# Cross-attention on one core: the reciprocal and the division of a pair's sums in other chunks of VectorE's program

## The chip, the cores and the metric

One core of one Trainium2 chip runs the whole program in one launch. The metric is device time in microseconds (us), median of 3 runs. Five engines work side by side, each in the order of its own program, and wait for one another by semaphores: TensorE (PE in the profile, its weight loads PEld), VectorE (DVE), ScalarE (ACT), GpSimd (POOL) and SyncE (SP), which issues the transfers.

## The reference

A block of three layers on x (4 x 256 x 256): cross-attention to a context of 4096 rows, a gated recurrence, a mixture of experts. The change lies in the first, which is, cut down:

```
h, d = 16, 64
q = layernorm(x) @ Wq ; k = context @ Wk ; v = context @ Wv     # 16 heads of 64
sim  = einsum('bhid,bhjd->bhij', q, k) * d ** -0.5
attn = softmax(sim, axis=-1)                                   # over 4096 keys
out  = einsum('bhij,bhjd->bhid', attn, v)
x    = x + out.reshape(b, n, h * d) @ Wo + bo
```

The softmax is divided out late: the kernel sums exp(sim - max) times v and exp(sim - max) itself, and divides one by the other once for each head.

## The kernel before

Attention takes the first five sixths of the time. It works on **pairs** of heads, 32 in all (4 batches of 16 heads), numbered p = 0 to 31. Two pairs make a quad, the unit in which each engine's program is written (`quad`, in which t counts 16 steps, `pi` is the pair within the quad and `s` the step within the pair). A step is one **chunk** of 512 of the 4096 keys; a pair has 8 chunks, s = 0 to 7. In a chunk:

- TensorE computes the scores of the chunk in two halves (L345), sums exp times values (L353), and does the **job** of the step: it projects a later chunk's keys (K job, L308) or values (V job, L319). The table `JOBS` says which. The job of the last chunk (s = 7) is a K job in even pairs and a V job in odd ones; that of the fifth chunk (s = 4) is a V job in even pairs and a K job in odd ones.
- Before a pair begins, the largest score of each of its rows is estimated from 16 **guesses** (L337), that TensorE makes during the pair before, two or so a chunk, all into the same two banks of PSUM. VectorE reduces each to its maxima (`chunk_max`, L688), and the next guess waits for that. `ROUNDS[s]` says where: chunk 3 has guesses 5 and 6, chunk 4 has 7, 8 (in the middle of its job) and 9. At the pair's end `negate_max` (L692) makes the row maxima, ScalarE spreads them on a diagonal (L544), and TensorE turns that into a row (`row_max`, L358).
- ScalarE writes ("seeds") that row into the banks of the scores (L549), where TensorE's scores are added to it, and takes the exponential (L613). GpSimd adds the exponentials up (L865), and folds the total at the pair's end (L870).
- VectorE **drains** the job (`drain`): copies a V job's result to SBUF (L673), or subtracts ScalarE's rounded copy from a K job's result (L669). TensorE's next job, and the next pair's first scores, wait for it.

The sums of pair p - 1 come late, within pair p: TensorE adds them over the partitions behind chunk 2 (L363), VectorE copies them to `Otn` at the head of chunk 3 (`copy_l`, L706), takes the reciprocal in place (`invert_l`, L710) and multiplies the weighted sum `Ou` by it (`divide`, L716). Nobody reads the product until the head of pair p + 1: there TensorE does, in this order, `row_max`, the projection of the next queries (L299), the output projection of that product (`project_out`, L368, which waits for `ot_ready` and for the drain of the last chunk's job), the scores of chunk 0 and then the job of chunk 0. This job waits for `x_added`, since it writes the bank of the output projection, which VectorE's `add_rows` (L723) reads. On VectorE the head of a pair is: copy of the weighted sum (L702), the two parts of the queries (L696, L698), a copy of the row of maxima out of PSUM (L788, which waits for both seeds of chunk 0), `add_rows`, and a second copy of the row into a score bank (L793, which waits for the exponentials of chunk 0; the scores of chunk 1 wait for it).

In the last quad of each of the first three batches (pairs 6 and 7, 14 and 15, 22 and 23) the next batch's context is refreshed; ScalarE and VectorE then have one more instruction in some chunks (L537, L665), and ScalarE's last one stands ahead of the seeds of the quad's second pair.

Of the kernel before, what the change touches and what calls it, by code (L numbers as in the profile page):

```python
# [20 lines left out]
NC = KEYS // CH  # L21
# [6 lines left out]
def cross_attention(nc, nb, top, d):  # L28
# [4 lines left out]
    with ctx:  # L33
# [113 lines left out]
        def has_job(t, final):  # L147
            return not (final and t >= NEXT_QUAD)
# [513 lines left out]
        def _(dve):  # L662
            def context_lo(j, src):
                k = slice(j * CH, j * CH + CH)
                dve.tensor_tensor(C[:, 3:6, k], src, C[:, 0:3, k].bitcast(F32), ALU.subtract).then_inc(cready, 1)  # L665
# [9 lines left out]
            def drain(it, job, banks):  # L675
                for side in range(2):
                    if job[0] == "K":
                        dve.wait_ge(k_hi, 2 * k_num(it, job) + side + 1)
                        keys_lo(job[1] % 2, job[2], side, banks[side])
                    else:  # L680
                        if side == 0:
                            dve.wait_ge(v_ps, v_num(it, job) + 1)
                        copy_v(job[1] % 8, side, banks[side])

            def chunk_max(pair, n):
                dve.wait_ge(g_ps, 16 * pair + n + 1)
                c, t = CHUNK[n // 2], n % 2
                dve.tensor_reduce(amx[:, :, t, c], psG, AX.X, ALU.max).then_inc(g_max, 1)  # L688

            def negate_max(pair):  # L690
                dve.wait_ge(g_max, 16 * pair + 16)
                dve.tensor_reduce(nmx[:, :], amx[:, :, :, :].rearrange("p h t c -> p (h t) c"), AX.X, ALU.max, negate=True).then_inc(m_ready, 1)  # L692

            def split_q(slot, pair):
                dve.wait_ge(q_ps, pair + 1)
                dve.tensor_scalar(qh[:, slot, :], psQ, float(DH) ** -0.5, None, ALU.mult).then_inc(q_hi, 1)  # L696
                dve.wait_ge(q_hi, pair + 1)
                dve.scalar_tensor_tensor(out=ql[:, slot, :], in0=psQ, scalar=float(DH) ** -0.5, in1=qh[:, slot, :].bitcast(F32),  # L698
                                         op0=ALU.mult, op1=ALU.subtract).then_inc(q_ready, 1)

            def copy_o():
                dve.tensor_copy(Ou[:, :], psO).then_inc(o_sb, 1)  # L702

            def copy_l(pair):
                dve.wait_ge(l_ps, pair)
                dve.tensor_copy(Otn[:, :], psL).then_inc(l_sb, 1)  # L706

            def invert_l(pair):
                dve.wait_ge(l_sb, pair)
                dve.reciprocal(Otn[:, :], Otn[:, :]).then_inc(rl_ready, 1)  # L710

            def divide(pair):

                dve.wait_ge(rl_ready, pair)
                dve.wait_ge(o_sb, pair)
                dve.tensor_tensor(Otn[:, :], Ou[:, :], Otn[:, :], ALU.mult).then_inc(ot_ready, 1)  # L716

            def add_rows(slot, pair):
                dve.wait_ge(out_ps, pair + 1)
                if pair:  # L720
                    dve.wait_ge(x_added, pair)
                rows = x1[:, bass.ds(slot * RT, RT), :].rearrange("p o n -> p (o n)")
                dve.tensor_tensor(rows, psX, rows, ALU.add).then_inc(x_added, 1)  # L723
# [50 lines left out]
            def quad(it, b, g, last, final):  # L774
                for t in range(PER):
                    pi, s = t // NC, t % NC
                    p, T = it * 2 + pi, it * PER + t
                    more = not (final and pi == 1)
                    if s == 0:
                        if p:  # L780
                            dve.wait_ge(pv_done, T + 2)
                            if p > 1:
                                dve.wait_ge(ot_ready, p - 1)
                            copy_o()
                        if more:
                            split_q(1 - pi, p + 1)
                        dve.wait_ge(seeded, 2 * T + 2)
                        dve.tensor_copy(NM[:, :, :].rearrange("p h n -> p (h n)"), psN).then_inc(nm_sb, 1)  # L788
                        if p > 1:
                            add_rows((p - 2) // NC, p - 2)  # L790
                        dve.wait_ge(p_ready, 2 * T + 2)
                        dve.wait_ge(nm_sb, p + 1)
                        dve.tensor_copy(ps[:, score_bank(t, 1) + 1, :].rearrange("p (k n) -> p k n", k=2),  # L793
                                        NM[:, 1:2, :].to_broadcast([P, 2, ROWS])).then_inc(seeded_h1, 1)
                    if s == 3 and p:
                        copy_l(p)
                    if more:
                        for n in ROUNDS[s][0:3]:
                            if n is not None:
                                chunk_max(p + 1, n)  # L800
                        if s == NC - 1:
                            negate_max(p + 1)
                    if s == NC - 1 and p:
                        invert_l(p)
                    if has_job(t, final):
                        drain(it, JOBS[t], [low_bank(t), psB])
                    if s == NC - 1 and p:
                        divide(p)
                    if more and ROUNDS[s][3] is not None:
                        chunk_max(p + 1, ROUNDS[s][3])  # L810
                    if last and t - 1 in REFRESH:
                        j = REFRESH[t - 1]
                        dve.wait_ge(chi, b * 4 + 4 + j + 1)
                        context_lo(j, craw[:, :, :])

            loops(quad)
            dve.wait_ge(pv_done, PAIRS * NC + 2)
            dve.wait_ge(ot_ready, PAIRS - 1)
# [1050 lines left out]
```

## Time and profile before

| | before |
|---|---|
| median of 3 runs | 2157.14 us (2156.6 to 2158.4) |
| the profiled execution | 2159.99 us |
| its span on the core | 2158.2 us |
| TensorE busy | 2030.0 us (94%) |
| VectorE busy | 1453.8 us (67%) |
| ScalarE busy | 1310.5 us (61%) |
| GpSimd busy | 1440.0 us (67%) |

The span is the time from the first to the last instruction on the core; the execution's time has 1.8 us more around it. Matmuls overlap in the pipeline and their ends are modelled, so that a busy TensorE is not one that never waits: where it matters, starts are compared with starts.

### The profile page before, as it was taken

The page shows a single profiled execution, that of the slowest core. Times are in us where ns is not written, and L with a number is a line of the kernel's source. Part 1 is how long each engine was busy: PE and PEld are TensorE (multiplying, and loading weights), DVE is VectorE, ACT ScalarE, POOL GpSimd, SP SyncE. Part 2 cuts the span into 40 slices and gives each one's busy share as a digit, 9 for nine tenths or more (in the row PEclk, how much of TensorE's full clock was granted, in tenths as well). Part 3 has the DMA queues.
Part 4 walks back from the last instruction along what each step waited for, and adds up shares of the span by engine and source line. Part 5 has one row for each costly group of instructions (what it writes and reads, how often), then busy time and mean ns, then how long its engine had stood idle before and what let it go on. Part 6 is the DMA issues. An engine that isn't in the chain of part 4 may idle for free. (4 is left out here: it accounts for less than half of the span.)

```text
span 2158.2 us, 47291 instructions
## 1 busy us (share of the span) xinstructions
PE 2030.0 (94%) x19694; PEld 1488.0 (69%) x19694; DVE 1453.8 (67%) x1819; ACT 1310.5 (61%) x1586; POOL 1440.0 (67%) x685
## 2 busy tenths in 40 slices
PE   5899999999999999999999999999999976779998
PEld 4677777767777777777777777777777743335466
DVE  5666666766666667666666676666666626987757
ACT  4576767676767676767676767676767662011333
POOL 3577777767777777677777777777777783633227
PEclk8999999999999999999999999999999998889999
DMA  8110101110101011101010121010010003003222
GB/s 212 30 26 14 29 20 37 45 46 14 29 14 28 22 35 47 43 14 28 15 27 24 32 50 40 16 26 26 17 28 4 4 4 150 0 9 101 86 58 70
DMA packets 45762, 82.13 MB, mean 38 GB/s; under 512 B 7120, under 2 KB 29008, under 8 KB 44912
## 3 DMA queue, kind: packets, MB, share of 16 engines
q1 hardware_dynamic: 45552, 79.10, 13.3%
q8 instruction: 160, 2.62, 0.5%
q14 instruction: 50, 0.41, 0.1%
HBM read 74.03 MB, written 5.05 MB: 37 GB/s over the span
## 5 line engine op out<-in xcount | busy, mean ns | idle before, releaser
L865 POOL TENSOR_TENSOR acc<-acc,PR 128x1024 f32<-128x1024 f32 x480 | 1154.9, 2406 | 332.6 <-ACT PR L613 292.1
L688 DVE TENSOR_REDUCE amx<-ps 128x2 f32<-128x1024 f32 x512 | 626.6, 1224 | 393.1 <-PE ps L337 393.1
L613 ACT ACTIVATE PR<-ps 128x1024 f32<-128x1024 f32 x512 | 518.6, 1019 | 219.5 <-PE ps L345 214.4
L549 ACT ACTIVATE ps<-NM 128x1024 f32<-128x1024 f32 x416 | 427.2, 1028 | 189.5 <-DVE V L673 144.9
L353 PE MATMUL ps<-PR,V 128*64 128x256 f32 x4096 | 500.8, 386 | 6.0 <-ACT PR L613 6.0
L353 PEld LDWEIGHTS ps<-PR,V 128*64 128x64 f32 x4096 | 271.0, 137 | 168.9 <-issue 30.0
L345 PE MATMUL ps<-qh,KH 64*128 64x256 f32 x2048 | 328.3, 309 | 17.2 <-ACT ps L549 14.5
L319 PE MATMUL ps<-wv,C 64*128 64x256 f32 x4608 | 315.5, 281 | 0.3 <-DVE wv L752 0.3
L308 PE MATMUL ps<-C,wk 64*128 64x512 f32 x2304 | 309.9, 396 | 4.3 <-DVE C L665 3.9
L319 PEld LDWEIGHTS ps<-wv,C 64*128 64x128 f32 x4608 | 305.7, 187 | 9.7 <-DVE wv L752 0.7
L345 PE MATMUL ps<-ql,KH 64*128 64x256 f32 x2048 | 300.0, 279 | 0.0
L345 PE MATMUL ps<-qh,KL 64*128 64x256 f32 x2048 | 299.8, 279 | 0.0
L345 PEld LDWEIGHTS ps<-qh,KH 64*128 64x128 f32 x2048 | 204.4, 186 | 119.7 <-issue 114.7
L308 PEld LDWEIGHTS ps<-C,wk 64*128 64x128 f32 x2304 | 223.6, 189 | 37.0 <-issue 4.8
L337 PE MATMUL ps<-KH,qh 64*128 64x512 f32 x1024 | 219.3, 418 | 19.8 <-DVE amx L688 13.0
L345 PEld LDWEIGHTS ps<-ql,KH 64*128 64x128 f32 x2048 | 205.4, 187 | 4.4
L669 DVE TENSOR_TENSOR KL<-ps,KH 128x512 fp32r<-128x512 f32 x256 | 164.5, 684 | 62.1 <-ACT KH L540 62.1
L345 PEld LDWEIGHTS ps<-qh,KL 64*128 64x128 f32 x2048 | 205.0, 186 | 0.0
L1736 POOL TENSOR_TENSOR qm<-M,qr 128x512 f32<-128x512 f32 x64 | 81.6, 1275 | 125.8 <-DVE M L1504 123.6
L540 ACT ACTIVATE KH<-ps 128x512 fp32r<-128x512 f32 x256 | 138.5, 593 | 39.7 <-PE ps L308 36.1
L673 DVE COPY V<-ps 128x512 f32<-128x512 f32 x248 | 158.1, 679 | 5.5 <-PE ps L319 5.5
L337 PEld LDWEIGHTS ps<-KH,qh 64*128 64x128 f32 x1024 | 100.2, 187 | 72.5 <-issue 42.6
(197 smaller groups left out, 1737.6 us busy)
## 6 DMA issues: line engine op xcount, KB each, us to landing
wk<-wk_split SPq DMA_DIRECT2D x62, 192.0 KB, 3.2
wv<-wv_split SPq DMA_DIRECT2D x30, 384.0 KB, 5.2
bc<-wm_rows SPq DMA_DIRECT2D x32, 256.0 KB, 4.2
craw<-in_ctx SPq DMA_DIRECT2D x30, 256.0 KB, 4.0
we<-in_we SPq DMA_DIRECT2D x10, 768.0 KB, 4.5
wq<-in_wq SPq DMA_DIRECT2D x32, 128.0 KB, 3.0
wo<-in_wo SPq DMA_DIRECT2D x64, 64.0 KB, 2.2
craw<-in_ctx SPq DMA_DIRECT2D x30, 128.0 KB, 3.9
```

The lines of the kernel that those rows point to most:

```text
L308: mm = pe.matmul(out, wk[half(h), slot, 3 * w + t, :], C[half(h), 3 * c + t, j * CH:j * CH + CH], start=(i == 0), stop=(i == len(PARTS) - 1))
L319: mm = pe.matmul(out[:, k * 256:k * 256 + 256], C[half(h), 3 * c + t, keys], wv[half(h), 3 * w + t, :], start=(i == 0 and k == 0), stop=(i ...
L337: mm = pe.matmul(ps[:, 4 + h, :], qh[half(h), slot, t * P:t * P + P], KH[half(h), slot, c, :], start=True, stop=True)
L345: mm = pe.matmul(ps[:, first_bank + h, k * ROWS:k * ROWS + ROWS], keys_of[half(h), slot, c, keys], q[half(h), slot, :], start=False, stop= ...
L353: mm = pe.matmul(psO[half(h), :], V[:, c * KT + 2 * hf + k, hd * DH:hd * DH + DH], PR[:, slot, h, k, :], start=(first and hf == 0 and k == ...
L540: act.activation(KH[:, slot, j + 4 * side, :], bank, ACT.Copy).then_inc(k_hi, 1)
L549: act.activation(ps[:, first_bank:first_bank + 2, :].rearrange("p h (k n) -> p h k n", k=2), row.unsqueeze(2).to_broadcast([P, 2, 2, ROWS] ...
L613: act.activation(PR[:, pr_slot(t, hf), :, :, :].rearrange("p h k n -> p (h k n)"), ps[:, bank:bank + 2, :].rearrange("p h n -> p (h n)"), ...
L669: dve.tensor_tensor(KL[:, slot, c, :], bank, KH[:, slot, c, :].bitcast(F32), ALU.subtract).then_inc(k_lo, 1)
L673: dve.tensor_copy(V[:, k:k + 2, :].rearrange("p a n -> p (a n)"), bank).then_inc(v_sb, 1)
L688: dve.tensor_reduce(amx[:, :, t, c], psG, AX.X, ALU.max).then_inc(g_max, 1)
L865: pool.tensor_tensor(flat(acc[:, :, :, :]), flat(acc[:, :, :, :]), flat(PR[:, pr_slot(t, hf), :, :, :]), ALU.add).then_inc(acc_done, 1)
```

## The change

The reciprocal and the division of the sums of pair p - 1 leave the last chunk of pair p. The reciprocal now stands in chunk 3 behind the drain of that chunk's job, the division in chunk 4 behind the drain of that chunk's job, ahead of the maxima of guess 9. The instructions are the same and as many. The two behind the loop, for the last pair, stay.

```
-                    if s == NC - 1 and p:
-                        invert_l(p)
                     if has_job(t, final):
                         drain(it, JOBS[t], [low_bank(t), psB])
-                    if s == NC - 1 and p:
+                    if s == 3 and p:
+                        invert_l(p)
+                    if s == 4 and p:
                         divide(p)
                     if more and ROUNDS[s][3] is not None:
                         chunk_max(p + 1, ROUNDS[s][3])
```

VectorE at the end of an even pair before: the maxima of guesses 14 and 15 (L688), their negation (L692), the reciprocal, the drain of the K job (L669), the division, and the head of the next pair (L702 on).

```order
L688 TENSOR_REDUCE amx<-ps 128x2 x2
L692 TENSOR_REDUCE nmx<-amx 128x4
L710 RECIPROCAL Otn<-Otn 128x256
L669 TENSOR_TENSOR KL<-ps,KH 128x512 x2
L716 TENSOR_TENSOR Otn<-Ou,Otn 128x256
L702 COPY Ou<-ps 128x256
L696 TENSOR_SCALAR qh<-ps 128x256
```

The same place in the changed kernel:

```order
L688 TENSOR_REDUCE amx<-ps 128x2 x2
L692 TENSOR_REDUCE nmx<-amx 128x4
L669 TENSOR_TENSOR KL<-ps,KH 128x512 x2
L702 COPY Ou<-ps 128x256
L696 TENSOR_SCALAR qh<-ps 128x256
```

The drain follows the negated maxima directly, and the head of the next pair follows the drain.

VectorE in chunks 3 and 4 of an even pair before: the copy of the sums (L706), the maxima of guesses 5 and 6, the drain of chunk 3 (L669), the maxima of 7 and 8, the drain of chunk 4 (L673), the maxima of 9 (and of 10 and 11, which are chunk 5).

```order
L706 COPY Otn<-ps 128x256
L688 TENSOR_REDUCE amx<-ps 128x2 x2
L669 TENSOR_TENSOR KL<-ps,KH 128x512 x2
L688 TENSOR_REDUCE amx<-ps 128x2 x2
L673 COPY V<-ps 128x512 x2
L688 TENSOR_REDUCE amx<-ps 128x2 x3
```

The same place in the changed kernel:

```order
L706 COPY Otn<-ps 128x256
L688 TENSOR_REDUCE amx<-ps 128x2 x2
L669 TENSOR_TENSOR KL<-ps,KH 128x512 x2
L710 RECIPROCAL Otn<-Otn 128x256
L688 TENSOR_REDUCE amx<-ps 128x2 x2
L673 COPY V<-ps 128x512 x2
L716 TENSOR_TENSOR Otn<-Ou,Otn 128x256
L688 TENSOR_REDUCE amx<-ps 128x2 x3
```

The reciprocal stands ahead of the maxima of guess 7, the division ahead of those of guess 9. The order of the other engines does not change.

## Rows read from the trace of the kernel before

**Rows 1.** Windows, attention: length, busy PE, PEld, DVE, ACT, POOL, clock, DMA.
```profile
150.00:1750.00 1600.00, 1568.13 (x17274) 1204.24 (x17270) 1077.44 (x1253) 1123.47 (x1335) 1174.13 (x509) 1.00 0.10 26
```

**Rows 2.** PE's waits, 200 to 1700 us: total, times, longest.
```profile
PE ps L345 <- ACT ps L549: 12.9, 12, 2.3
PE ps L368 <- DVE Otn L716: 6.6, 11, 0.9
```

**Rows 3.** Timeline of DVE, from pair 16 to 17: start, length, xcount, [idle before].
```profile
983.00 1.74 DVE L710 RECIPROCAL Otn<-Otn 128x256 f32<-128x256 f32 x1
984.91 1.29 DVE L669 TENSOR_TENSOR KL<-ps,KH 128x512 fp32r<-128x512 f32 x2 [0.17 <-ACT KH L540]
986.12 1.22 DVE L716 TENSOR_TENSOR Otn<-Ou,Otn 128x256 f32<-128x256 f32 x1
...
988.57 0.68 DVE L788 COPY NM<-ps 128x512 f32<-128x512 f32 x1
989.17 0.68 DVE L723 TENSOR_TENSOR x<-ps,x 128x512 f32<-128x512 f32 x1
991.45 0.69 DVE L793 COPY ps<-NM 128x512 f32<-128x512 f32 x1 [1.60 <-ACT PR L613]
```

**Rows 4.** Timeline of PEld, head of pair 17.
```profile
985.55 0.85 PEld L299 LDWEIGHTS ps<-xnT_sb,wq 128*128 128x128 f32 x4
987.39 0.73 PEld L368 LDWEIGHTS ps<-wo,Otn 128*128 128x128 f32 x4 [0.98 <-DVE Otn L716]
...
989.96 1.95 PEld L308 LDWEIGHTS ps<-C,wk 64*128 64x128 f32 x18
992.26 0.21 PEld L345 LDWEIGHTS ps<-qh,KH 64*128 64x128 f32 x2 [0.35 <-issue]
```

**Rows 5.** Timeline of ACT, heads of pairs 16 and 17, the two seeds.
```profile
933.46 1.93 ACT L549 ACTIVATE ps<-ps 128x1024 f32<-128x1024 f32 x2 [1.61 <-PE ps L358]
...
985.99 1.93 ACT L549 ACTIVATE ps<-ps 128x1024 f32<-128x1024 f32 x2 [0.62 <-PE ps L358]
```

**Rows 6.** Timeline of DVE, head of pair 16.
```profile
936.03 0.68 DVE L723 TENSOR_TENSOR x<-ps,x 128x512 f32<-128x512 f32 x1
```

**Rows 7.** Timeline of DVE, chunk 4 of pairs 15 and 16: maxima 7; 7, 9.
```profile
909.04 1.23 DVE L688 TENSOR_REDUCE amx<-ps 128x2 f32<-128x1024 f32 x1 [1.08 <-PE ps L337]
...
961.67 1.23 DVE L688 TENSOR_REDUCE amx<-ps 128x2 f32<-128x1024 f32 x1 [1.13 <-PE ps L337]
...
965.98 1.21 DVE L688 TENSOR_REDUCE amx<-ps 128x2 f32<-128x1024 f32 x1
```

**Rows 8.** Timeline of PE, chunk 4 of pair 15: K job around guess 8.
```profile
909.55 1.08 PE L308 MATMUL ps<-C,wk 64*128 64x512 f32 x8
910.47 0.40 PE L337 MATMUL ps<-KH,qh 64*128 64x512 f32 x2
910.70 1.30 PE L308 MATMUL ps<-C,wk 64*128 64x512 f32 x10
912.05 0.38 PE L345 MATMUL ps<-qh,KH 64*128 64x256 f32 x2
```

**Rows 9.** Timeline of PE, chunk 4 of pair 16: V job around guess 8; guess 10.
```profile
962.18 1.13 PE L319 MATMUL ps<-wv,C 64*128 64x256 f32 x16
963.14 0.40 PE L337 MATMUL ps<-KH,qh 64*128 64x512 f32 x2
963.37 1.37 PE L319 MATMUL ps<-wv,C 64*128 64x256 f32 x20
964.68 0.39 PE L345 MATMUL ps<-qh,KH 64*128 64x256 f32 x2
...
968.51 0.40 PE L337 MATMUL ps<-KH,qh 64*128 64x512 f32 x2
```

**Rows 10.** Timeline of POOL: chunk 4 of pair 16, end of pair 16.
```profile
962.02 4.93 POOL L865 TENSOR_TENSOR acc<-acc,PR 128x1024 f32<-128x1024 f32 x2 [1.27 <-ACT PR L613]
...
985.79 1.27 POOL L870 TENSOR_TENSOR accf<-acc 128x512 f32<-128x512 f32 x1
```

## The prediction

> **What bounds the kernel now.** I read the windows first, then the waits of TensorE, then the timelines of each engine at the two places that the change touches: the head of a pair, which the two instructions leave, and the fifth chunk (s = 4), which they enter. In attention TensorE is busy 1568 of 1600 us at full clock (1.00) [rows 1]: it is the bound, and an edit on VectorE counts only as far as it shortens or makes a wait of TensorE. The list of waits names two that matter [rows 2]: TensorE's output projection waits for the division, 6.6 us in 11 places, 0.6 us each; its scores wait for ScalarE's seeds, 12.9 us in 12 places with up to 2.3 us in one, which are the refreshed quads. Because matmul ends are modelled, shorter waits do not show as idle time; I find them by comparing starts.
>
> **What leaves the head of a pair.** Take the head of pair 17, behind a K job. VectorE runs the reciprocal (1.74 us), the drain, which ends at 984.91 + 1.29 = 986.20, and the division, which ends at 986.12 + 1.22 = 987.34 [rows 3]. TensorE's loads for the output projection start at 987.39, after 0.98 us of idle time for the division; the loads ahead of them ended at 985.55 + 0.85 = 986.40 [rows 4]. The reciprocal itself hides: the drain behind it waited 0.17 us more for ScalarE, so the drain stays where it is. What goes is the wait for the division: the loads could start at 986.41, 0.98 us earlier, since the drain is done at 986.20.
>
> Next in line is the job of the chunk, at 989.96 [rows 4]. It waits for `add_rows`, which ends at 989.17 + 0.68 = 989.85, 0.11 before. `add_rows` stands behind the copy of the row of maxima (988.57), and this waits for both seeds, which end at 985.99 + 1.93 = 987.92 [rows 5]. The seeds hang on the row of maxima, not on the division, and don't move. So the copy can start at 987.95 in place of 988.57, and everything behind it comes 0.62 us earlier: that, not 0.98, is the gain at the job. Behind the job, the scores of chunk 1 start at 992.26, 0.12 after the second copy into a score bank (991.45 + 0.69 = 992.14) [rows 3, 4]. That copy hangs on the exponentials of chunk 0, whose scores move by the whole 0.98, so it no longer binds; 18 matmuls of the job need 18 x 0.115 = 2.07 us by the rate of rows 8 (8 in 0.92) where 992.26 - 989.96 = 2.30 stand now. That is 0 to 0.23 more; I take the middle, 0.12. **Gain 0.74 us a head behind a K job.** There are 15 such heads with a moved division (pairs 3, 5, ... 31); in three (7, 15, 23) ScalarE's refresh makes the seeds late, and the 2.3 us waits say that they bind, so nothing is gained; the last has no job, and I count it at nothing too. 11 x 0.74 = 8.1 us (11 is also the number of waits in rows 2). Bounds: 11 x 0.62 = 6.8 and 11 x 0.98 = 10.8.
>
> The heads behind a V job gain nothing. In pair 16 the seeds end at 933.46 + 1.93 = 935.39 [rows 5], and `add_rows` starts at 936.03 [rows 6], 0.64 behind; the copy between them takes 0.60 (988.57 to 989.17 [rows 3]). It hangs on the seeds already, as it will in pair 17 after the change, and the job hangs on it.
>
> **What enters chunks 3 and 4.** The reciprocal comes between the drain of chunk 3 and the maxima of guess 7. Before them VectorE idles 1.08 us in pair 15 (odd) and 1.13 in pair 16 (even), waiting for the guess [rows 7]. An instruction here starts 0.08 before the recorded end of the one ahead (drain 986.20, division 986.12 [rows 3]), so the reciprocal takes 1.74 - 0.08 = 1.66 from a start 0.08 early: the maxima of 7 start 1.58 behind the drain, later by 0.50 (odd) and 0.45 (even). Guess 8, in the middle of the job, needs them. They end at 909.04 + 1.23 = 910.27 and 961.67 + 1.23 = 962.90; guess 8 starts at 910.47 and 963.14 [rows 8, 9], so 0.20 and 0.24 behind. How near it can follow: a load that waits starts 0.05 behind its releaser (987.34, 987.39 [rows 3, 4]), and its matmul I put one step of 0.12 behind that, 0.17 together. That leaves a slack of 0.03 and 0.07, and guess 8 starts later by 0.47 and 0.38.
>
> Not all of it is lost. Behind the job come the scores of chunk 5, which wait for a seed. In pair 15, 8 matmuls of the job take 0.92 us, so that the 10 behind guess 8 need 1.15, but the scores start 1.35 behind their start: 0.20 of hidden waiting [rows 8]. In pair 16, 16 take 0.96, so 20 need 1.20, and 1.31 pass: 0.11 [rows 9]. That seed follows exponentials whose scores TensorE has issued ahead of guess 8, so it does not move, and the delay shrinks to 0.27 in either. **Loss 0.27 us a pair**, in the 30 pairs (1 to 30) that still make guesses: 30 x 0.27 = 8.1 us. Bounds: with no slack and no absorption 15 x 0.50 + 15 x 0.45 = 14.3; with a lag of 0.05 alone, 15 x (0.50 - 0.15 - 0.20) + 15 x (0.45 - 0.19 - 0.11) = 4.5.
>
> The division I cost at nothing, since the maxima of guess 9 have room. In pair 16 GpSimd adds until 962.02 + 4.93 = 966.95 [rows 10]. At the head of pair 17 the division ended 0.28 behind GpSimd's fold (985.79 + 1.27 = 987.06, 987.34 [rows 3, 10]), so it seems to wait for GpSimd; here it would then end at 967.23, the maxima of 9 start at 967.15 in place of 965.98 [rows 7] and end at 968.36. Guess 10 comes at 968.51 [rows 9], with the loss 968.78, and can come at 968.53. The cover is 0.25 us thick; if it is gone, each 0.1 beyond costs 1.5 us over 15 pairs. In odd pairs I take the same.
>
> **Sum.** -8.1 + 8.1 = 0.0 us on the profiled execution, 2159.99 us, which lies 2.85 us (0.13%) above the median of the runs, 2157.14. I forecast 2157.1 for the median. What a measurement of this kernel can tell from no change is about 0.2%, 4.3 us.
>
> **Rivals.**
>
> *Slower: nothing is absorbed.* If the seed for chunk 5 comes later with guess 8, or the hidden 0.20 and 0.11 are the transition between two kinds of matmul, guess 8's delay stays whole: 15 x (0.47 + 0.38) = 12.8 us against a gain of 6.8 to 8.1, 4.7 to 6.0 us slower, 2161.8 to 2163.1. It decides from a loss of 0.42 us a pair on. For it: the maxima of 7 and guess 8 are the tightest pair of rows here. Against it: K jobs show the larger gap, as a wait would, and a transition would cost both jobs alike.
>
> *Faster: guess 8 hardly moves.* If it can follow its maxima by 0.05, the loss is 4.5, and if the output projection's whole 0.98 reaches the job, the gain is 10.8: 3.6 to 6.3 us faster, 2150.8 to 2153.5. For it: the wait for the division is the one that the profile names. Against it: `add_rows` ends 0.11 ahead of the job's loads in pair 17, about as far as the second copy ends ahead of the scores that wait for it (0.12): the distance of a releaser.
>
> *Much slower: the division meets GpSimd.* In rows 3 the division took 1.22 us and ended just behind a GpSimd instruction. If in chunk 4 it comes to stand behind a fresh addition (4.93 for two [rows 10], so 2.46 each), the maxima of 9 come 2.5 us later still, guess 10 by about 2.2, and 15 to 30 such pairs cost 33 to 66 us: 2190 or more. The Trainium skill, "SBUF — State Buffer", section "SBUF: two separate sides", has a rule of this kind: VectorE with two SBUF inputs and GpSimd hold a shared port exclusively, and whoever comes second waits for the whole instruction. The trace agrees for the division (0.28 behind the fold's end). Against the rival: GpSimd has a gap of its own behind 966.95, until the next exponentials, and the division falls in it.
>
> **Chances.** The forecast 0.55, nothing absorbed 0.20, the division against GpSimd 0.03, guess 8 hardly moves 0.22. The forecast's own error reaches a little over the 4.3 us on both sides, and the rivals begin near it: faster 0.24, same 0.53, slower 0.23. The range reaches from 2151 to 2162.5; it leaves out the far ends of the two bounds (10.8 with 4.5, 14.3 with 6.8) and the rare case.
>
> **What would show it.** After: no wait of TensorE for the division in the list of waits; at a head behind a K job the loads of the output projection at 1.0 us behind `row_max`'s start and the job 0.6 us earlier, the heads behind V jobs unchanged; in chunk 4 a new wait of guess 8 for the maxima, with no idle time of VectorE ahead of the maxima of 7; the distance of the scores of chunk 5 from guess 8 shorter by 0.2 and 0.1. Heads 3 to 29 that gain nothing, maxima of 9 that end later than 1.2 us behind their old place, or a division longer than 1 us in chunk 4 would make it wrong.

## The result, and the profile after

| | before | after |
|---|---|---|
| median | 2157.05 us (2154.65 to 2158.73, 11 runs) | 2151.76 us (2148.25 to 2152.81, 11 runs) |
| ratio | | 0.9971, 95% interval 0.9963 to 0.9978 |
| span of the profiled execution | 2158.2 us | 2150.2 us |

The changed kernel is faster by 0.29%, 4.7 to 8.0 us by the interval, where no change was forecast. The time lies inside the stated range, but that it would be faster had only a chance of 0.24.

TensorE's list of waits between 200 and 1700 us, which answers [rows 2] (total, times, longest):

```profile
PE ps L345 <- ACT ps L549: 13.1, 12, 2.4
PE ps L337 <- DVE amx L688: 4.9, 3, 1.6
PE ps L308 <- DVE x L723: 0.7, 2, 0.3
```

The wait for the division (6.6 us in 11 places before) is gone. The wait for the maxima of a guess (L337) has three places only, although guess 8 was to wait 30 times: between matmuls, whose ends are modelled, its waits leave next to nothing (in pair 15, below, 0.08 us). The list of the waits of TensorE's weight loads (PEld) in the same stretch shows them; two of its lines before, then one after:

```profile
PEld ps L368 <- DVE Otn L716: 17.1, 28, 1.3
PEld ps L337 <- DVE amx L688: 7.1, 13, 1.6
```

```profile
PEld ps L337 <- DVE amx L688: 18.6, 40, 1.9
```

The loads of the output projection had waited for the division in 28 places before, so behind V jobs too, and not only in the 11 places of [rows 2].

**The head of pair 17** (timeline of VectorE, then of TensorE's loads), which answers [rows 3, 4]:

```profile
979.91 1.29 DVE L669 TENSOR_TENSOR KL<-ps,KH 128x512 fp32r<-128x512 f32 x2 [1.83 <-ACT KH L540]
981.12 0.41 DVE L702 COPY Ou<-ps 128x256 f32<-128x256 f32 x1
...
982.96 0.69 DVE L788 COPY NM<-ps 128x512 f32<-128x512 f32 x1 [0.21 <-ACT ps L549]
983.57 0.68 DVE L723 TENSOR_TENSOR x<-ps,x 128x512 f32<-128x512 f32 x1
985.62 0.69 DVE L793 COPY ps<-NM 128x512 f32<-128x512 f32 x1 [1.37 <-ACT PR L613]
```

```profile
980.46 0.19 PEld L358 LDWEIGHTS ps<-diag,ones_r 128*128 128x128 f32 x1 [0.39 <-issue]
...
981.45 0.84 PEld L368 LDWEIGHTS ps<-wo,Otn 128*128 128x128 f32 x4
...
984.36 1.95 PEld L308 LDWEIGHTS ps<-C,wk 64*128 64x128 f32 x18 [0.25 <-issue]
986.43 0.21 PEld L345 LDWEIGHTS ps<-qh,KH 64*128 64x128 f32 x2
...
987.39 0.63 PEld L353 LDWEIGHTS ps<-PR,V 128*64 128x64 f32 x8
```

From the load of `row_max` (980.46) the output projection's loads start after 0.99 us, with no idle time. The copy of the row of maxima now waits for the seed (0.21), `add_rows` ends at 984.25, and the job's loads follow 0.11 later, 3.90 us into the head. The loads of the scores of chunk 1 start 5.97 into it, 0.12 behind the end of the second copy (986.31), as they did before (992.14 and 992.26 [rows 3, 4]). The loads of the step behind these scores (L353) start 6.93 into the head; before they started 7.74 into it, by this row:

```profile
993.19 1.49 PEld L353 LDWEIGHTS ps<-PR,V 128*64 128x64 f32 x16
```

**Chunk 4 of pair 15** (VectorE, then TensorE), which answers [rows 7, 8]:

```profile
902.76 1.74 DVE L710 RECIPROCAL Otn<-Otn 128x256 f32<-128x256 f32 x1
904.41 1.17 DVE L688 TENSOR_REDUCE amx<-ps 128x2 f32<-128x1024 f32 x1
...
909.18 0.42 DVE L716 TENSOR_TENSOR Otn<-Ou,Otn 128x256 f32<-128x256 f32 x1
909.51 1.22 DVE L688 TENSOR_REDUCE amx<-ps 128x2 f32<-128x1024 f32 x1
```

```profile
904.44 1.11 PE L308 MATMUL ps<-C,wk 64*128 64x512 f32 x8
905.63 0.51 PE L337 MATMUL ps<-KH,qh 64*128 64x512 f32 x2
905.98 1.32 PE L308 MATMUL ps<-C,wk 64*128 64x512 f32 x10
907.13 0.28 PE L345 MATMUL ps<-qh,KH 64*128 64x256 f32 x2
907.25 0.28 PE L345 MATMUL ps<-ql,KH 64*128 64x256 f32 x2
...
907.84 0.40 PE L337 MATMUL ps<-KH,qh 64*128 64x512 f32 x2
```

The maxima start without idle time behind the reciprocal and end at 905.58; guess 8 follows 0.05 later, longer by 0.11 (0.51 for 0.40). From the job's start to its part behind guess 8 it is 1.54 us, where it was 910.70 - 909.55 = 1.15: the delay is 0.39. Then 10 matmuls take 1.15 in place of 1.35. So far the steps are the prediction's, with 0.39 for its 0.47. The next step it did not have: the 12 matmuls of the scores, from 907.13 to guess 9 at 907.84, take 0.71. Before they took from 912.05 [rows 8] to the second of these rows of the kernel before, 0.79:

```profile
912.24 0.31 PE L345 MATMUL ps<-ql,KH 64*128 64x256 f32 x2
...
912.84 0.42 PE L337 MATMUL ps<-KH,qh 64*128 64x512 f32 x2
```

The whole difference stands in the first step, from the first two matmuls to the next two: 0.19 us before (912.05 to 912.24), 0.12 after (907.13 to 907.25). The weight loads of these scores, before and after:

```profile
912.02 0.21 PEld L345 LDWEIGHTS ps<-qh,KH 64*128 64x128 f32 x2 [0.44 <-issue]
```

```profile
906.90 0.22 PEld L345 LDWEIGHTS ps<-qh,KH 64*128 64x128 f32 x2
```

After, the load starts 0.23 us ahead of its matmuls, beside those of the job. Before, it starts behind the wait, and the record of its matmuls begins 0.03 later, with the load not over. I read this as follows: a wait costs its gap and, on top, the weight load that it leaves with nothing beside it. In the 22 pairs of the table below the first step is 0.19 us before and 0.12 after on average, and the second 0.12 in both; that it is the load is my reading of these rows, and no run varies the load.

In odd pairs the division takes 0.42 us, but it uses up the room of guess 10, whose load starts 0.05 behind the end of the maxima of guess 9 (909.51 + 1.22 = 910.73):

```profile
910.78 0.19 PEld L337 LDWEIGHTS ps<-KH,qh 64*128 64x128 f32 x2
```

In pair 16, which answers [rows 9, 10], the division meets GpSimd (VectorE, GpSimd):

```profile
961.18 0.97 DVE L716 TENSOR_TENSOR Otn<-Ou,Otn 128x256 f32<-128x256 f32 x1
962.08 1.21 DVE L688 TENSOR_REDUCE amx<-ps 128x2 f32<-128x1024 f32 x1
```

```profile
956.94 4.93 POOL L865 TENSOR_TENSOR acc<-acc,PR 128x1024 f32<-128x1024 f32 x2 [1.25 <-ACT PR L613]
```

GpSimd ends at 961.87, the division at 962.15, 0.28 later as worked out, and guess 10 does not wait. That agrees with the exclusive port of the Trainium skill ("SBUF — State Buffer", section "SBUF: two separate sides"), where the second to come waits for the whole instruction.

**By pairs.** The length of a pair, from the start of one `row_max` (L358) to the next, is the same to 0.1 us in most pairs outside the refreshed quads. Means over 11 odd pairs (3, 5, 9, 11, 13, 17, 19, 21, 25, 27, 29) and 11 even ones (2, 4, 8, 10, 12, 16, 18, 20, 24, 26, 28), in us:

| kernel | odd | even |
|---|---|---|
| before | 53.33 | 52.50 |
| after | 52.60 | 52.51 |
| reciprocal alone moved | 53.45 | 52.52 |
| one column | 52.48 | 52.43 |
| guess 8 later | 52.56 | 52.44 |
| reciprocal in halves | 52.48 | 52.43 |
| longer reciprocal | 53.20 | 53.10 |
| before, seed late | 53.44 | 52.60 |
| after, seed late | 52.62 | 52.53 |
| halves, add_rows first | 52.48 | 52.32 |

Between the `row_max` of pair 2 and that of pair 30 the profiled executions differ by 1503.05 - 1495.43 = 7.6 us, and 11 x 0.72 (before rounding) = 7.9 of it stand in the odd pairs. The six pairs of the refreshed quads are left out: together they took 338.9 us before and 339.1 after, and 337.2 to 342.4 in the other runs. What moves them I can't say.

### The profile page after: what moved, and what is told of

Same layout as the page of the kernel before. It is cut to its first block and busy times, and to the rows that moved or that the text cites. A ratio compares the mean times of both kernels' runs of the same rounds, so it can differ in the third digit from the quotient of the medians.

```text
span 2150.2 us, 47291 instructions
## 1 busy us (share of the span) xinstructions
PE 2024.6 (94%) x19694; PEld 1487.3 (69%) x19694; DVE 1444.1 (67%) x1819; ACT 1310.3 (61%) x1586; POOL 1439.6 (67%) x685
## 5 line engine op out<-in xcount | busy, mean ns | idle before, releaser
L688 DVE TENSOR_REDUCE amx<-ps 128x2 f32<-128x1024 f32 x512 | 624.9, 1220 | 330.4 <-PE ps L337 330.4
L353 PE MATMUL ps<-PR,V 128*64 128x256 f32 x4096 | 501.4, 386 | 5.8 <-ACT PR L613 5.8
L353 PEld LDWEIGHTS ps<-PR,V 128*64 128x64 f32 x4096 | 271.2, 137 | 169.1 <-issue 26.8
L345 PE MATMUL ps<-qh,KH 64*128 64x256 f32 x2048 | 322.1, 304 | 17.1 <-ACT ps L549 15.0
L337 PE MATMUL ps<-KH,qh 64*128 64x512 f32 x1024 | 222.0, 425 | 22.3 <-DVE amx L688 13.6
L669 DVE TENSOR_TENSOR KL<-ps,KH 128x512 fp32r<-128x512 f32 x256 | 164.6, 685 | 89.3 <-ACT KH L540 89.3
L673 DVE COPY V<-ps 128x512 f32<-128x512 f32 x248 | 159.2, 684 | 18.9 <-PE ps L319 18.9
L337 PEld LDWEIGHTS ps<-KH,qh 64*128 64x128 f32 x1024 | 99.4, 186 | 83.0 <-issue 42.6
```

The source lines that it names most:

```text
L337: mm = pe.matmul(ps[:, 4 + h, :], qh[half(h), slot, t * P:t * P + P], KH[half(h), slot, c, :], start=True, stop=True)
L345: mm = pe.matmul(ps[:, first_bank + h, k * ROWS:k * ROWS + ROWS], keys_of[half(h), slot, c, keys], q[half(h), slot, :], start=False, stop= ...
L353: mm = pe.matmul(psO[half(h), :], V[:, c * KT + 2 * hf + k, hd * DH:hd * DH + DH], PR[:, slot, h, k, :], start=(first and hf == 0 and k == ...
L669: dve.tensor_tensor(KL[:, slot, c, :], bank, KH[:, slot, c, :].bitcast(F32), ALU.subtract).then_inc(k_lo, 1)
L673: dve.tensor_copy(V[:, k:k + 2, :].rearrange("p a n -> p (a n)"), bank).then_inc(v_sb, 1)
```

## The experiments

**The reciprocal alone moved** (division left in the last chunk):

```
                     if s == 3 and p:
                         invert_l(p)
-                    if s == 4 and p:
+                    if s == NC - 1 and p:
                         divide(p)
```

Expected: 

> The reciprocal stands in chunk 3 as in the changed kernel, the division stays in the last chunk behind the drain: the cost of the reciprocal alone, without the gain of the division. Theory A (the delay of guess 8 is mostly absorbed by the seed's wait and the restart behind it): 0.12 us lost in odd pairs and 0.10 in even ones, 3.3 us in all, 0.15% slower than before; the division behind a K job still ends with GpSimd's fold, so the heads gain nothing. Theory B (the loss is what was forecast, 0.27 us a pair, and the heads gain more than the traces seem to say): 8.1 us, 0.38% slower.

Measured: ratio 1.0012 (1.0003 to 1.0021), 2.6 us slower, near the total of theory A, but not by its parts: the odd pair grows by 0.13, the even one by 0.01 and not by 0.10. The head behind a K job is as it was; the loads of its output projection:

```profile
986.87 0.73 PEld L368 LDWEIGHTS ps<-wo,Otn 128*128 128x128 f32 x4 [0.98 <-DVE Otn L716]
```

The 0.98 us of waiting are those of [rows 4] to the hundredth, with no reciprocal near: behind a K job the division's place alone makes the gain. The head behind a V job gains by the reciprocal's leaving. At the head of pair 16 the loads of the output projection in the kernel before, then VectorE's division and these loads in this run:

```profile
934.21 0.73 PEld L368 LDWEIGHTS ps<-wo,Otn 128*128 128x128 f32 x4 [0.32 <-DVE Otn L716]
```

```profile
931.84 0.43 DVE L716 TENSOR_TENSOR Otn<-Ou,Otn 128x256 f32<-128x256 f32 x1
```

```profile
933.39 0.84 PEld L368 LDWEIGHTS ps<-wo,Otn 128*128 128x128 f32 x4
```

The loads start 1.29 us behind `row_max` before (932.92), 0.98 here (932.41), with no wait. Behind a V job the reciprocal had held up the drain, and with it the division, which then ended 0.28 behind GpSimd's fold; without it the division starts ahead of the fold (0.43 us long in place of 0.99). That is worth about 0.1 us in an even pair, as much as the reciprocal costs it in chunk 4.

**Both on one column:**

```
-            def invert_l(pair):
+            def invert_l(pair, n=1):
                 dve.wait_ge(l_sb, pair)
-                dve.reciprocal(Otn[:, :], Otn[:, :]).then_inc(rl_ready, 1)
+                dve.reciprocal(Otn[:, 0:n], Otn[:, 0:n]).then_inc(rl_ready, 1)
```

and the same in `divide`; behind the loop n is 256. Expected: 

> Reciprocal and division stand where the changed kernel has them, but inside the loop each works on 1 column of 256 in place of all (the output is not the reference's): the gain of the heads without the cost in chunk 4. Theory A: heads gain 11 x 0.81 + 15 x 0.10 = 10.4 us against before, 0.48% faster, about 3 us more than the changed kernel. Theory B: 8.1 us more than the changed kernel, 0.65% or more faster than before.

Measured: ratio 0.9956 (0.9943 to 0.9969), 9.5 us faster than before. Theory A: without the cost the heads give 0.84 us in odd pairs and 0.07 in even ones, 11 x 0.84 + 15 x 0.07 = 10.3 us, and the changed kernel's pairs are longer by 0.12 and 0.08.

**Guess 8 later:**

```
-                after = MIDDLE[job[0], close]
+                after = MIDDLE[job[0], close] + late * (2 if job[0] == "K" else 4)
```

with `late` set for s == 4. Expected: 

> The changed kernel with guess 8 two parts later in a K job of chunk 4 and four parts later in a V job (0.47 us on TensorE): guess 8 then no longer waits for the maxima of guess 7. Theory A: the remaining 0.10 to 0.12 us a pair go, 3.3 us faster than the changed kernel, 0.45 to 0.5% faster than before. Rival: what chunk 4 still loses isn't at guess 8 (guess 9 and 10, VectorE being late as a whole): no faster than the changed kernel, 0.3% faster than before, or slower if the later drain holds up the seed.

Measured: ratio 0.9964 (0.9951 to 0.9978). By its time it can't be told from the changed kernel; by pairs it is shorter by 0.05 (odd) and 0.07 (even), somewhat under half and nearly all of what chunk 4 lost. Guess 8 is thus where the even pairs lost it. It is where the odd ones lost it, too: in all 11 of them guess 9 comes as early as in the run with the halves (the next one), to 0.03 us. The rest is a cost of this edit, at guess 10. The later drain puts the division beside GpSimd (0.73 us in pair 17, in place of 0.42), the maxima of guess 9 stand behind it and end at 1012.10, and the load of guess 10 starts 0.06 later; the job of chunk 5 then starts 0.06 us later behind guess 10 than with the halves (mean of the 11 pairs). VectorE and TensorE's load in pair 17:

```profile
1010.24 0.73 DVE L716 TENSOR_TENSOR Otn<-Ou,Otn 128x256 f32<-128x256 f32 x1
1010.89 1.21 DVE L688 TENSOR_REDUCE amx<-ps 128x2 f32<-128x1024 f32 x1
```

```profile
1012.16 0.19 PEld L337 LDWEIGHTS ps<-KH,qh 64*128 64x128 f32 x2
```

**The reciprocal in halves:**

```
-                    if s == 3 and p:
-                        invert_l(p)
-                    if s == 4 and p:
-                        divide(p)
+                    if s in (3, 5) and p:
+                        invert_l(p, s // 4)
                     if more and ROUNDS[s][3] is not None:
                         chunk_max(p + 1, ROUNDS[s][3])
+                    if s == 6 and p:
+                        divide(p)
```

(Not shown: the lines that give each call its 128 columns, and that let `divide` wait for both halves.)

Expected: 

> The reciprocal in two halves of 128 columns, one behind the drain of chunk 3, one behind that of chunk 5, the division at the end of chunk 6: each half, some 0.9 us, fits into the 1.1 us that VectorE idles there ahead of guesses 7 and 12. Theory A: no guess is delayed, 3.3 us faster than the changed kernel, 0.45 to 0.5% faster than before. Theory B: 8.1 us faster than the changed kernel. Rival: the division in chunk 6 waits for GpSimd and delays the maxima of guess 15: no better than the changed kernel.

Measured: ratio 0.9945 (0.9931 to 0.9959), 2145.91 us: the fastest by ratio, and its interval lies below that of the changed kernel. VectorE in chunks 3 to 6 of pair 16:

```profile
956.85 0.94 DVE L711 RECIPROCAL Otn<-Otn 128x128 f32<-128x128 f32 x1
958.07 1.23 DVE L688 TENSOR_REDUCE amx<-ps 128x2 f32<-128x1024 f32 x1 [0.28 <-PE ps L337]
...
969.60 0.94 DVE L711 RECIPROCAL Otn<-Otn 128x128 f32<-128x128 f32 x1
970.76 1.23 DVE L688 TENSOR_REDUCE amx<-ps 128x2 f32<-128x1024 f32 x1 [0.22 <-PE ps L337]
...
976.77 0.42 DVE L717 TENSOR_TENSOR Otn<-Ou,Otn 128x256 f32<-128x256 f32 x1
978.03 1.23 DVE L688 TENSOR_REDUCE amx<-ps 128x2 f32<-128x1024 f32 x1 [0.85 <-PE ps L337]
```

Behind each half VectorE still waits for the guess (0.28, 0.22), so no guess waits for it; the division has its 0.42 us. Its pairs are as long as those of the kernel with one column, to 0.01 us: nothing of the cost is left.

**A longer reciprocal:**

```
                         invert_l(p)
+                        dve.wait_ge(rl_ready, p)
+                        dve.reciprocal(scr[:, :], Otn[:, 0:64]).then_inc(scr_done, 1)
```

(Not shown: the new tile `scr`, and the waits for `scr_done` ahead of the next such reciprocal and of the division.)

Expected: 

> The changed kernel with a second reciprocal of 64 columns behind the first, into a tile that nobody reads: some 0.45 us more on VectorE ahead of the maxima of guess 7. Theory A (what the seed's wait and the restart behind it take up is 0.28 us in odd pairs and 0.20 in even ones and no more, and the changed kernel's delay of 0.40 and 0.31 already exceeds it): the 0.45 come on top whole, 30 x 0.45 = 13.5 us slower than the changed kernel, so 0.3 to 0.4% slower than before; the pair grows by 0.45. Rival (VectorE's delay in chunk 4 is made up later in the pair, wherever there is idle time): the pair grows by 0.1 or less, still 0.25% faster than before.

Measured: ratio 1.0019 (1.0009 to 1.0029), slower than before; the pair grows by 0.60 (odd) and 0.58 (even) over the changed kernel. The added instruction and TensorE's waits:

```profile
961.46 0.55 DVE L812 RECIPROCAL scr<-Otn 128x64 f32<-128x64 f32 x1
```

```profile
PE ps L339 <- DVE amx L690: 18.8, 28, 0.7
```

It takes 0.55 and starts 0.04 behind the first (there is a wait between them): all of it reaches TensorE, and guess 8 (L339 here) is in the list now. Theory A for the pairs, with a longer instruction than the 0.45 expected; nothing later in the pair makes up for it. The whole grew less than 30 such pairs: 11.1 us between the `row_max` of pairs 2 and 30 of the profiled executions, 13.0 of it in the 22 pairs of the table and -1.9 in the refreshed quads.

**The seed late**, in the kernel before and in the changed one:

```
                         act.wait_ge(p_ready, 2 * T + 2)
+                        if s == 4:
+                            act.activation(warm[:], zero[:], ACT.Exp)
```

Expected, in the kernel before: 

> The kernel before with an activation of one column (some 0.2 us) on ScalarE ahead of the seed that the scores of chunk 5 wait for. Theory A (these scores wait for the seed): the delay counts whole, 0.2 us in each of 31 pairs, some 6 us, 0.3% slower. Rival (the gap ahead of these scores is a transition between two kinds of matmul): no slower, since the seed has room.

Expected, in the changed one: 

> The same activation in the changed kernel. Theory A: there TensorE comes late to the scores of chunk 5 by the delay of guess 8, so the seed has room for about 0.1 us; the pair grows by 0.1 us, about half of what it grows in the kernel before with the same edit, and is then 0.8 us shorter than that one in odd pairs and as long or shorter by 0.1 in even ones; 0.2 to 0.25% faster than before. Rival (no wait for the seed in either): the pair stays as it is, 0.3% faster.

Measured: in the kernel before ratio 1.0012 (1.0003 to 1.0020), the pairs 0.12 and 0.10 longer; in the changed one 0.9963 (0.9950 to 0.9976), 0.02 and 0.01 longer. The seed moved by less than the 0.2 I had put for it (the kernel before, ScalarE):

```profile
962.58 0.20 ACT L634 ACTIVATE warm<-zero 128x1 f32<-128x1 f32 x1
962.68 1.01 ACT L549 ACTIVATE ps<-NM 128x1024 f32<-128x1024 f32 x1
```

The next instruction starts 0.10 behind, and 0.10 is what the pair grows by. So the scores of chunk 5 do wait for the seed in the kernel before, and the gap ahead of them is no transition between two kinds of matmul. In the changed kernel the delay of the seed, half of what I had put, cost nothing, and its time is the one that the rival named; it is the kernel before that puts the rival out.

**Halves, and add_rows first** (in the head of a pair, `add_rows` ahead of the wait for the seeds and the copy). Expected: 

> The kernel with the reciprocal in halves and the division in chunk 6, and in the head of a pair add_rows ahead of the copy of the row of maxima. The prediction's step under test: after the change the job of chunk 0 waits for add_rows, which waits behind that copy for the seeds. If so, add_rows ends some 0.7 us earlier and the job starts 0.2 us earlier, right behind the scores, in every head but the refreshed ones: 26 x 0.2 = 5 us, 0.75 to 0.8% faster than before. If the job does not wait for add_rows: as the kernel with the halves, 0.45 to 0.55% faster than before.

Measured: ratio 0.9947 (0.9931 to 0.9963), as the halves alone. VectorE and TensorE's loads in the head of pair 17, whose `row_max` has its load at 979.32:

```profile
981.59 0.69 DVE L724 TENSOR_TENSOR x<-ps,x 128x512 f32<-128x512 f32 x1
982.20 0.68 DVE L791 COPY NM<-ps 128x512 f32<-128x512 f32 x1
984.48 0.69 DVE L794 COPY ps<-NM 128x512 f32<-128x512 f32 x1 [1.60 <-ACT PR L613]
```

```profile
982.90 1.92 PEld L308 LDWEIGHTS ps<-C,wk 64*128 64x128 f32 x18
985.29 0.21 PEld L345 LDWEIGHTS ps<-qh,KH 64*128 64x128 f32 x2 [0.47 <-issue]
```

The job does start earlier, 3.58 us into the head in place of 3.90: it had waited for `add_rows`. But the expected 5 us did not come. The scores of chunk 1 start at 5.97, as without this edit, 0.12 behind the second copy (985.17), which waits for the exponentials. What the job gains, that wait takes back; only even pairs keep 0.11.

## Why the prediction was wrong

- *The wait for the division goes, the loads start 0.98 earlier.* Right: 0.95 (1.94 to 0.99 us behind `row_max`).
- *The job gains 0.62, since add_rows hangs on the seeds.* Right, and shown: 3.90 in place of 4.51 us into the head, and the job moves when `add_rows` does.
- *Behind it 0.12 more, as the second copy no longer binds.* Wrong in the reason and short in size. The loads of the scores of chunk 1 come 0.84 earlier in pair 17 (6.81 and 5.97 us into the head), 0.23 more than the job and the far end of the 0 to 0.23 whose middle was taken. They stand 0.12 behind the second copy in both kernels, and the run with `add_rows` first shows that this copy still holds them. The head ends 0.81 earlier, and by pairs the gain is 0.84, so the term was short by 0.10 a head.
- *Heads behind a V job gain nothing.* Off by 0.07 a head. Their job starts where it did, as forecast. But the reciprocal had held up the drain and the division there, which the prediction looked at behind a K job alone, where the drain hides it; without the wait the second copy comes earlier and no longer holds the scores of chunk 1, whose loads come 0.11 earlier (mean of the 11 even pairs).
- *The maxima of 7 start 0.50 and 0.45 later; the lag to guess 8 is 0.17.* The lag is right (0.05 and 0.11). But the maxima themselves took 1.17 where they had taken 1.23, so the delay was 0.39 to 0.40 (odd) and 0.31 (even), not 0.47 and 0.38.
- *The seed's wait takes up 0.20 and 0.11.* The mechanism is right, and the late seed shows it. Here is the step that failed: "the delay shrinks to 0.27 in either", the loss of 8.1 us. What is left is 0.12 and 0.08 us a pair (the changed kernel against the one with the halves), 15 x 0.12 + 15 x 0.08 = 3.0 us. Of the difference 0.07 to 0.08 a pair is the shorter delay of the point above. The rest is the seed's wait, which was worth 0.28 and not 0.20 in pair 15 (from the job's part behind guess 8 to guess 9 it is 912.84 - 910.70 = 2.14 before and 907.84 - 905.98 = 1.86 after): the gap, and the first step behind it, 0.19 in place of 0.12. The prediction had such a step for guess 8 (the 0.12 in its lag of 0.17) and left it out here.
- *The division costs nothing.* Right to 0.02 us a pair. It met GpSimd in pair 16 and cleared guess 10 there by little; in odd pairs it used up the room of guess 10.
- *Sum.* 8.1 - 8.1 = 0 became 10.3 - 3.0 = 7.3 us by pairs (the ratio gives 4.7 to 8.0). Both terms erred the same way, the loss by 5.1 us and the gain by 2.2.

Of the rivals, "nothing is absorbed" fell by the runs with the late seed. "Faster" named the right time (2150.8 to 2153.5) by luck, since both of its conditions failed: guess 8 did move, by 0.3 to 0.4, and 0.61 and not the whole 0.98 reached the job.

## What to carry to other kernels

Where an engine that bounds the kernel waits for little, measure the wait from the start of the last instruction that surely did not wait to the start of one well behind it, not by the gap alone: here a gap of 0.1 to 0.2 us ahead of the scores cost 0.07 more in the first step behind it. Look at the waits of the weight loads beside those of the matmuls: 28 waits for the division stood there, where the matmuls' list had 11. A long instruction on a helper engine delays the next handover by what it exceeds the idle time ahead of it, so cut it to that length: two halves of 0.94 us in idle stretches of 1.1 us cost nothing, one of 1.74 cost 0.1 us a pair. Undoing half of a change, and running the work on one column, split a gain and a loss that the total hides; compare the parts with their forecast as well, since a total can come out right while its parts do not, as with the reciprocal alone.

## What the runs showed of the hardware

- VectorE's reciprocal in fp32 took 1.74 us on 256 columns, 0.94 on 128 and 0.55 on 64: 6.25 ns a column, and some 0.15 fixed.
- A run of 12 score matmuls took 0.78 to 0.79 us where TensorE had waited for a seed ahead of it, and 0.71 to 0.72 where it had not, with the granted clock at 1.00 in both. The difference stands in the first step, 0.19 us in place of 0.12, where the wait left the weight load with no matmul beside it. That the load is the reason is a reading of the rows; no run tests it.
- The same reduction took 1.23 us where it had waited for its guess, 1.21 to 1.22 behind a division without a wait, and 1.16 to 1.17 behind a reciprocal without one.
- VectorE's multiply of two SBUF tiles took 0.42 us alone. Wherever it took longer than 0.5 (30 places before, 16 in the changed kernel), it ended 0.28 to 0.29 behind the end of a GpSimd instruction.
